# A graph network on one core: copying scanned rows in two halves, and an earlier one-hot on ScalarE

**Profile.** How to read it: one execution, slowest core, us unless ns; L and a number is a source line. 1 busy time by engine, 2 the same in 40 slices (tenths; PEclk the granted TensorE clock), 3 DMA queues, 4 the chain that set the end, 5 groups by cost and what they waited for, 6 DMA issues and landing times.

```text
span 2517.1 us, 51026 instructions
## 1 busy us (share of the span) xinstructions
PE 1928.7 (77%) x20449; PEld 1694.0 (67%) x20449; DVE 1782.7 (71%) x4193; ACT 931.1 (37%) x1072; POOL 1685.8 (67%) x1620
## 2 busy tenths in 40 slices
PE   2777787269995699967889945888878877689990
PEld 1777787259995699957788921555545544589990
DVE  7588888455554456535988863788888887688876
ACT  1377776334553244523444534000000000255552
POOL 7777775347775677756667741777777775667773
PEclk7899888579997799978999955999999999799995
DMA  6233333213222122214212215111111111422221
GB/s 231 71 115 115 114 119 112 76 34 82 67 68 51 47 75 73 61 31 171 65 53 67 54 40 228 48 50 50 50 49 50 50 49 38 161 63 67 68 61 21
DMA packets 83505, 194.77 MB, mean 77 GB/s; under 512 B 30864, under 2 KB 49624, under 8 KB 79554
## 3 DMA queue, kind: packets, MB, share of 16 engines
q1 hardware_dynamic: 31650, 139.14, 15.0%
q0 software_dynamic: 51744, 54.17, 11.7%
HBM read 107.89 MB, written 85.32 MB: 77 GB/s over the span
## 4 chain that ended last, share of the span: by engine, by line
PE 29%; DVE 26%; POOL 21%; issue 13%; ACT 7%; DMA 3%; ACTq 0%; DVEq 0%; POOLq 0%; SPq 0%
PE ps L778 26%; POOL edges_d L660 18%; DVE edges_d L1552 5%; DVE edges_d L1478 3%; DVE rows L1253 3%; POOL agg L660 3%; ACT scan L1058 2%; PE ps L953 2%; DVE bigT L1552 2%; DVE edges_d L1622 1%; ACT edges_d L1036 1%; ACT edges_d L1045 1%; DVE agg L1226 1%; DVE bigT L1622 1%; DVE smallT L1226 1%
## 5 line engine op out<-in xcount | busy, mean ns | idle before, releaser
L660 POOL DMA_INDIRECT edges_d<-tab_y_dram,attr x425 | 434.2, 1022 | 183.5 <-issue 129.2
L778 PE MATMUL ps<-nodes,edges_d 125*128 125x160 bf16 x7140 | 498.2, 234 | 60.6 <-DVE nodes L1520 39.2
L778 PEld LDWEIGHTS ps<-nodes,edges_d 125*128 125x128 bf16 x7140 | 497.9, 98 | 61.1 <-DVE nodes L1520 39.6
L778 PE MATMUL ps<-nodes,aggn 125*128 125x180 bf16 (+2 forms) x3546 | 394.5, 244 | 114.6 <-DVE rows L1253 56.6
L660 POOL DMA_INDIRECT rows<-tab_cheb_dram,src_i x374 | 381.2, 1019 | 148.7 <-issue 113.4
L848 PE MATMUL ps<-edges_d,scan 125*125 125x480 bf16 x1700 | 363.2, 370 | 109.0 <-DVE edges_d L2025 109.0
L848 PEld LDWEIGHTS ps<-edges_d,scan 125*125 125x125 bf16 x1700 | 227.4, 137 | 246.0 <-DVE edges_d L2025 113.6
L778 PE MATMUL ps<-nodes,agg 125*128 125x180 bf16 (+2 forms) x3564 | 338.0, 244 | 60.5 <-DVE rows L1253 60.5
L778 PEld LDWEIGHTS ps<-nodes,aggn 125*128 125x128 bf16 x3546 | 292.4, 101 | 119.9 <-issue 64.0
L778 PEld LDWEIGHTS ps<-nodes,agg 125*128 125x128 bf16 x3564 | 285.4, 101 | 65.0 <-DVE rows L1253 54.4
L660 POOL DMA_INDIRECT rows<-tab_dram,src_i x209 | 244.7, 1171 | 86.9 <-issue 59.1
(11 more groups left out here) (372 smaller groups left out, 3118.9 us busy)
## 6 DMA issues: line engine op xcount, KB each, us to landing
src<-srcT_dram SPq DMA_DIRECT2D x70, 437.5 KB
scan_dram<-scan SPq DMA_DIRECT2D x17, 1700.0 KB
scan_dram<-scan SPq DMA_DIRECT2D x34, 425.0 KB
tab_y_dram<-edges_d SPq DMA_DIRECT2D x5, 2880.0 KB, 8.2
scanD_dram<-scan SPq DMA_DIRECT2D x34, 400.0 KB
starts_dram<-scan SPq DMA_DIRECT2D x2, 3400.0 KB, 13.9
edges_d<-tab_y_dram,attr POOLq DMA_INDIRECT x425, 2.6
src<-srcT_dram SPq DMA_DIRECT2D x18, 375.0 KB
```

The costliest lines, as they stand in the source:

```text
L660: pool.indirect_dma_start(o, None, table, bass.IndirectOffsetOnAxis(index, 0)).then_inc(s, SLOT)
L778: ins = pe.matmul(column_ps(name, i), hots_[b][lot][:, i * NP:i * NP + P], parts_[:, part, at:at + PICKS * w], start=(lot == 0 and part == 0),
```

**Starting point.**

| | before |
|---|---|
| time, median of 3 runs | 2539.01 us (2536.9 to 2539.84) |
| the profiled execution: its own time, its span | 2518.87 us, 2517.1 us |
| busy: TensorE, VectorE, ScalarE, GpSimd | 77%, 71%, 37%, 67% |
| granted TensorE clock in gat (108 to 442 us), gatv2 (1187 to 1475), agnn (2200 to 2465) | 0.87, 0.94, 0.97 |
| TensorE busy in these three stretches | 258.55 of 334, 237.32 of 288, 241.77 of 265 us |
| gat: VectorE idle before the multiplies L1622, behind the exponentials L1040 | 36.3 us |
| gatv2, agnn: VectorE idle before the picks L1253, behind ScalarE's first pick L990 | 24.8 us, 33.0 us |
| gatv2, agnn: VectorE busy with the edge fill L1478 | 31.2 us, 31.2 us |
| copy of scanned rows L1058, median | 6492 ns (125x3300), 1726 ns (125x825) |

**Reference program.**

```python
# gat (4 heads of 32), gatv2 and agnn (1 head of 32) differ in the logits e, all have this core
emax  = segment_max(e, dst);  ee = exp(e - emax[dst])
denom = segment_sum(ee, dst); alpha = ee / denom[dst]
agg   = segment_sum(rows[src] * alpha[:, :, None], dst)     # rows: 32 features per head
# between them: Chebyshev sums (cheb0, cheb1), and a spline convolution after gatv2
x = layernorm(x + layer(x, ...))                            # after each of the four layers
```

**Change tried.** With four heads VectorE now signals after the second and after the fourth of a chunk's scans, and ScalarE copies the scanned rows in two parts of 66 feature rows, each behind its own signal. With one head ScalarE makes its one-hot for two chunks ahead directly behind the flip, before it waits for the exponentials' arguments; with four heads the one-hot stays where it was.

```diff
@@ ScalarE, softmax_pass, step @@
                         nc.scalar.activation(z[b][:, at:at + D, :], r[:, :, 0:D].rearrange("p t f -> p f t"),
                                              ACT.Copy).then_inc(rows_flipped, 1)
+                        if heads == 1:
+                            last_hot(k + 2, b, name)
                         act.wait_ge(vec_for_act, arg.up())
...
-                        last_hot(k + 2, b, name)
+                        if heads > 1:
+                            last_hot(k + 2, b, name)
...
                         nc.scalar.activation(maxima, running, ACT.Copy)
+                        if heads > 1:
+                            nc.scalar.activation(to[:, :, 0:2 * HG], of[:, :, 0:2 * HG], ACT.Copy)
+                            act.wait_ge(chunk_scanned, scanned.up())
+                            to, of = to[:, :, 2 * HG:], of[:, :, 2 * HG:]
                         nc.scalar.activation(to, of, ACT.Copy).then_inc(rows_turned, 1)
...
-                    chunks(act, [(arg, 2), (value, 2), (scanned, 2), (stored[0], SLOT), (stored[1], SLOT),
+                    halves_scanned = 2 if heads > 1 else 1
+                    chunks(act, [(arg, 2), (value, 2), (scanned, 2 * halves_scanned), (stored[0], SLOT),
...
@@ VectorE, scan_chunk @@
-                    ins.then_inc(chunk_scanned, 1)
-                    scanned.up()
+                        if c + width in (z[b].shape[1], 2 * width):
+                            ins.then_inc(chunk_scanned, 1)
+                            scanned.up()
```

More of the change, by code:

```diff
@@ L1057, in step @@
                         nc.scalar.activation(maxima, running, ACT.Copy)
+                        if heads > 1:
+                            nc.scalar.activation(to[:, :, 0:2 * HG], of[:, :, 0:2 * HG], ACT.Copy)
+                            act.wait_ge(chunk_scanned, scanned.up())
+                            to, of = to[:, :, 2 * HG:], of[:, :, 2 * HG:]
                         nc.scalar.activation(to, of, ACT.Copy).then_inc(rows_turned, 1)
                     per = SLOT * (L - PE_COLS[name])
-                    chunks(act, [(arg, 2), (value, 2), (scanned, 2), (stored[0], SLOT), (stored[1], SLOT),
-                                 (gathered[0], per), (gathered[1], per), (taken, 4), (seen, 4), (dve_hots, 2), (last_hots, 2)], step)
+                    halves_scanned = 2 if heads > 1 else 1
+                    chunks(act, [(arg, 2), (value, 2), (scanned, 2 * halves_scanned), (stored[0], SLOT),
+                                 (stored[1], SLOT), (gathered[0], per), (gathered[1], per), (taken, 4), (seen, 4),
+                                 (dve_hots, 2), (last_hots, 2)], step)
                     apply(ACT.Exp, cross[:, 0:heads * NP + heads])
```

**Outcome.** Run time went down by 1.5%.

The kernel takes 2500.34 us (median of 4 runs, 2498.85 to 2502.98) where the one before took 2537.95 us beside it (4 runs, 2535.95 to 2539.84). The ratio is 0.9853, with a 95% interval of 0.9836 to 0.987: faster by 33 to 42 us, 37.6 us by the medians.

The account below looks back on a forecast made before the run. It took a loop of VectorE's scans and ScalarE's copy, flip and exponentials to bound the four-head pass, with TensorE nearly full in most gatv2 chunks; -16 - 12 + 2 = -26 us gave 2513 us, 2498 to 2527 us 8 times in 10.

Parts of the forecast that it names:

- The four-head pass: Four-head pass (gat): copying after half the scans saves 1.0 us in each of 16 chunks, 16 us off.
- the saving of a chunk: Four-head pass: copy ends some 1.5 us earlier; VectorE caps the saving at about 1.4 us, TensorE a little lower; taken 1.0 us.
- gatv2: gatv2 pass: one-hot fits ScalarE's 3.67 us idle, pick stops keeping VectorE 1.26 us; about ten edge-fill chunks gain, 12 us off.
- agnn: agnn pass: only 1.90 us idle for the one-hot, exponentials about 1.4 us late, nearly the earlier pick's return; 2 us added.
- The sum: Whole kernel: -16 - 12 + 2 = -26 us, about 2513 us.
- The forecast's strongest way to a slower kernel: agnn's late exponentials cost 1.4 us in 17 chunks, TensorE and GpSimd hold the other passes: 2563 us; slower given chance 0.05.

**Why the prediction was right, and which term was too small.**

The main cause: in the four-head pass ScalarE's copy of the scanned rows starts behind half of VectorE's scans and no longer behind all of them. With this part alone the kernel fell from 2522.72 to 2499.47 us, ratio 0.991 (0.9891 to 0.9929), and the pass from 331.1 to 310.4 us. With the copy cut in two but both halves behind all four scans, the time was 2525.94 us, slightly over the kernel before (ratio 1.0011, 1.0001 to 1.0022).

**The four-head pass: -16 us forecast, -20 us measured.** The mechanism held: copy, flip, exponentials, multiplies and scans form one loop through two engines, and a copy that starts 1.2 us ahead of the scans' end, where it started 0.3 us behind it, is about that much less idle time on VectorE (1.99 us ahead of the multiplies before, 0.53 in most chunks after). The mis-sized term was the saving of a chunk, taken as 1.0 us because the last pick waits for TensorE's product. 20.0 us over 16 steps is 1.25 us. TensorE's limit showed in three chunks of the pass, where the multiplies still idle 1.3 to 1.8 us; in 11 of 17 they idle 0.53 to 0.60, and VectorE, busy 18.3 us of a chunk's 19.2, sets the pace.

The forecast put one saving on every chunk, and the product's length differs between chunks. The windows of the changed kernel's trace over two products (start and end, us, busy time of TensorE, its weight loads, VectorE, ScalarE and GpSimd, granted clock as a share of full speed, DMA share, GB/s) show it:

```profile
298.60:299.60 1.00, 1.00 (x13) 1.00 (x14) 1.00 (x4) 1.00 (x2) 0.69 (x2) 1.00 0.01 1
299.70:303.00 3.30, 3.30 (x24) 3.29 (x23) 3.20 (x11) 3.30 (x2) 2.69 (x3) 0.50 0.09 16
303.20:314.10 10.90, 10.90 (x143) 10.90 (x142) 10.23 (x12) 7.18 (x8) 8.51 (x8) 1.00 0.61 209
317.70:323.50 5.80, 5.74 (x39) 5.73 (x40) 5.13 (x18) 5.80 (x6) 4.58 (x5) 0.50 0.26 88
323.80:334.60 10.80, 10.80 (x140) 10.63 (x138) 10.70 (x10) 5.75 (x4) 8.58 (x8) 1.00 0.47 152
```

The first product runs from 298.58 to 314.36, 15.8 us, the second from 317.76 to 334.64, 16.9 us, and both follow an idle time of TensorE of some 3.4 us. The first starts at the full 2.4 GHz, falls to 1.2 GHz after 1.1 us and stays there for some 3.3 us. For the second the clock had fallen 1.1 us ahead of its start, and its first 5.7 us run at 1.2 GHz.

Of the pass's 15 products of 180 matmuls two ran at a mean granted clock of 1.00 and took 14.1 us, ten at 0.89 to 0.91 took 15.4 to 15.8, and three at 0.83 to 0.85 took 16.5 to 17.0. These three are those of the three chunks in which the copy starts late and the multiplies idle 1.3 to 1.8 us. Why the clock fell earlier for some products than for others is not shown.

**gatv2: -12 us forecast, -12.6 measured.** The one-hot fits into ScalarE's idle time ahead of the exponentials, 3.67 us before and 0.38 after, and the pick behind it no longer holds VectorE back behind the scan. With the early one-hot alone the pass took 262.0 us, with the whole change 261.8. The gain came where the forecast had put it, in about ten chunks that also carry VectorE's edge fill: the first nine steps from flip to flip became 11.3 us shorter, the last seven 1.3.

**agnn: +2 us forecast, +1.6 measured.** There the idle time was 1.90 us for a one-hot of 3.4, so the exponentials wait for it: the multiplies idle 1.75 us instead of 0.41, and the picks behind the scan 1.26 us less. With agnn's one-hot put back the pass took 255.6 us instead of 257.1. The sign and the size came out, but not from a little in every chunk: 1.3 us of the loss fell in the first chunk, where ScalarE's load of its function table, 1.28 us, no longer lies in the idle time. The forecast did not name this load, so its size is in part luck. TensorE, busy 241 of the pass's 256 us before, left little room for a gain there.

**The sum: -26 us forecast, -37.6 measured beside the kernel before, interval -33 to -42.** The three passes became 31.0 us shorter, 5.0 more than forecast, and 4.0 of these are the four-head pass. The split copy alone took 23.3 us off and the early one-hot alone 10.7, 34 in all, which lies inside the interval; both together, but for agnn's one-hot, took 2488.95 us in one execution, 33.8 under 2522.72. The 6.6 us between the passes and the whole stay open, and the forecast has no term for them. Stages that the change does not touch moved by as much from one profiled execution to another: the one between gatv2 and agnn by up to 18 us, the one between gat and gatv2 from 743 us in the changed kernel to between 746 and 750 in the others. Of the executions of the kernel before near 2538 us none was profiled.

The forecast's strongest way to a slower kernel, agnn's late exponentials at 1.4 us in each of 17 chunks with nothing gained elsewhere, did not come about: they were as late as forecast, but the chunks of agnn behind the first took together only 0.2 us more than before, and the other two passes did gain.

**What to carry to other kernels.**

When one engine's work on a tile feeds another engine in a loop, look at when the second engine is free: here it was free 1.7 us before the last of four scans ended, so a signal behind half of them was worth about 1.2 us a chunk, and the cut itself cost about 0.13. Work that nobody waits for soon, such as the one-hot for two chunks ahead, belongs in the engine's idle time, but the idle time has to be measured pass by pass: 3.67 us held a work of 3.4, and 1.90 us did not. Look at a pass's first chunk by itself, as what happens only there, here the load of a function table, can take the same idle time. Subtract pass lengths rather than spans when a stage that was not touched differs between two profiled executions.

**What the hardware showed.**

- Two products of 180 matmuls, each behind an idle time of TensorE of about 3.4 us, ran 3.3 and 5.7 us at half the full granted clock: in one the clock fell 1.1 us after the product began, for the other 1.1 us before. They took 15.8 and 16.9 us, and behind the second TensorE, and not VectorE, held the chunk up.
- ScalarE's copy of the scanned rows, which reads fp32 values 25 elements apart, took 6492 ns for 3300 elements and 1726 ns for 825: (6492 - 1726) / 2475 = 1.93 ns per element. Its broadcast copy of 3168 elements took 2.92 us, 0.92 ns per element. The Trainium skill, in "ScalarE: Activation LUTs", section "What ACT_TABLE_LOAD costs", has one element per cycle at 1.2 GHz, 0.833 ns, for every function. The broadcast copy is near that; for the copy that reads across the tile the measurement decides, 2.3 times as much.
- The 425 gathers of the spline stage took 1015 to 1022 ns each in five profiled executions and 1058 in the sixth, 15 to 18 us of the program.
